# Moving the last query-key projection from the value stage into the first attention head

**Profile.** One profiled execution on the slowest core, in us unless ns is written; L12 is line 12 of the kernel. 1 busy time (PEld: TensorE's weight loads), 2 busy tenths in 40 slices (PEclk: granted clock), 3 DMA queues, 4 the chain that ended last, 5 costly groups with the idle time before them and its releaser, 6 DMA issues.

```text
span 960.7 us, 19299 instructions
## 1 busy us (share of the span) xinstructions
PE 926.2 (96%) x8056; PEld 680.3 (71%) x8056; DVE 701.3 (73%) x1467; ACT 384.1 (40%) x499; POOL 237.1 (25%) x351
## 2 busy tenths in 40 slices
PE   6499999999999999999999999999999999999997
PEld 5377788875567778885547878887555777888643
DVE  5679777757778877757697887776767887774862
ACT  3352477531043357743005337763102434774000
POOL 3610444310001244430000234441001123443000
PEclk9799999999999999999999999999999999999999
DMA  9491000030319000030029700003020900002100
GB/s 259 131 2 1 1 3 2 8 83 1 110 22 2 1 2 3 3 90 1 22 89 24 1 1 2 3 2 90 1 88 18 7 2 1 3 2 64 28 1 22
DMA packets 51225, 28.69 MB, mean 30 GB/s; under 512 B 35137, under 2 KB 47810, under 8 KB 50498
## 3 DMA queue, kind: packets, MB, share of 16 engines
q1 hardware_dynamic: 50994, 27.06, 25.1%
q10 hardware_dynamic: 144, 0.39, 0.1%
HBM read 22.99 MB, written 4.33 MB: 28 GB/s over the span
## 4 chain that ended last, share of the span: by engine, by line
PE 89%; DVE 5%; ACT 2%; issue 2%; POOL 1%; DMA 0%; SPq 0%; DVEq 0%; POOLq 0%
PE PS L1216 23%; PE PS L1116 15%; PE PS L1135 15%; PE PS L1083 8%; PE PS L1056 5%; PE PS L1154 5%; PE PS L1156 5%; PE PS L1155 5%; PE PS L960 4%; DVE v_sb L807 3%; PE PS L977 1%; ACT p_sb L602 1%; POOL v_lo L410 1%; PE PS L992 1%; PE PS L1002 1%
## 5 line engine op out<-in xcount | busy, mean ns | idle before, releaser
L782 DVE CUSTOM_DVE_ANT_0 PS<-PS,causal_row 128x640 f32<-128x640 f32 (+7 forms) x256 | 192.4, 774 | 80.1 <-PE PS L1083 79.7
L1216 PE MATMUL PS<-qk,o_w 128*128 128x512 f32 x512 | 226.7, 594 | 0.1
L602 ACT ACTIVATE p_sb<-PS 128x768 f32<-128x768 f32 (+7 forms) x256 | 155.7, 649 | 160.3 <-PE PS L1116 159.5
L1216 PEld LDWEIGHTS PS<-qk,o_w 128*128 128x128 f32 x512 | 94.6, 190 | 107.5 <-issue 103.3
L807 DVE COPY_PREDICATED v_sb<-p_sb,PS 128x512 f32<-128x512 uint32 x224 | 152.8, 739 | 18.2 <-PE PS L1156 15.4
L1135 PE MATMUL PS<-v_sb,p_sb 128*64 128x65 f32 x4608 | 157.5, 224 | 0.5
L1135 PEld LDWEIGHTS PS<-v_sb,p_sb 128*64 128x64 f32 x4608 | 143.0, 138 | 19.5 <-issue 11.9
L430 POOL TENSOR_SCALAR_AFFINE_SELECT p_sb<-p_sb 128x128 f32<-128x128 f32 x256 | 91.4, 368 | 204.7 <-ACT p_sb L602 202.8
L1116 PE MATMUL PS<-q_hl,k_hh 128*128 128x512 f32 (+3 forms) x384 | 119.1, 364 | 4.6 <-ACT p_sb L602 3.6
L870 DVE SCALAR_TENSOR_TENSOR qk<-k_hh,PS 128x1024 f32<-128x1024 f32 x96 | 112.9, 1216 | 9.0 <-PE PS L1216 6.9
L1116 PE MATMUL PS<-q_hm,k_l 128*128 128x512 f32 (+3 forms) x384 | 108.1, 346 | 0.0
(11 more groups left out here) (139 smaller groups left out, 960.0 us busy)
## 6 DMA issues: line engine op xcount, KB each, us to landing
k_hh<-sel_rows SPq DMA_DIRECT2D x24, 256.0 KB, 4.8
v_lo<-v_lower SPq DMA_DIRECT2D x3, 2048.0 KB, 7.7
x_sb<-x SPq DMA_DIRECT2D x4, 512.0 KB, 3.8
qk<-v_exp SPq DMA_DIRECT2D x1, 2048.0 KB, 11.0
o_w<-o_exp SPq DMA_DIRECT2D x4, 512.0 KB, 13.1
v_lower<-v_lo SPq DMA_DIRECT2D x1, 2048.0 KB, 6.3
q_hl<-sel_rows SPq DMA_DIRECT2D x8, 256.0 KB, 4.2
out<-v_sb SPq DMA_DIRECT2D x4, 512.0 KB, 3.5
```

Of the source, the lines that this page charges most:

```text
L602: nc.scalar.activation(p_sb[:, h % 2, P_AT[j]:P_AT[j + 1]], src, ACT.Exp, scale=SCALE).then_inc(prob_ready, 1)
L782: v.tensor_tensor_reduce(keys_of, keys_of, causal_row[:, N - 128 * (t + 1):N], 1.0, -3e38, ALU.add, ALU.max, m8[:, h % 2, t:t + 1]).then_i ...
L1216: last = mm(bank(i), o_w[:, n, :], z[:, n % Z_SLOTS, i * 512:(i + 1) * 512], start=n == 0, stop=n == HP * E - 1)
```

**Timings so far.**

| What | Value |
|---|---|
| median of 3 runs | 962.48 us (962.21 to 962.5) |
| profiled execution, own time | 962.38 us |
| its span | 960.7 us |
| granted TensorE clock, mean | 0.99 |
| PE busy | 926.2 us (96%) |
| DVE busy | 701.3 us (73%) |
| ACT busy | 384.1 us (40%) |
| POOL busy | 237.1 us (25%) |

**Reference program.**

```python
q = (x @ w_q).reshape(b, n, HEADS, DIM_HEAD).transpose(0, 2, 1, 3)
k = (x @ w_k).reshape(b, n, HEADS, DIM_HEAD).transpose(0, 2, 1, 3)
gates = jax.nn.sigmoid((x @ w_gate).reshape(b, n, HEADS, EXPERTS).transpose(0, 2, 1, 3))
sel = jnp.argmax(gates, axis=-1)
gm = jax.nn.one_hot(sel, EXPERTS, dtype=x.dtype) * gates
values = jnp.einsum('bhne,ehdk,bnd->bhnk', gm, value_experts, x)
sim = jnp.einsum('bhid,bhjd->bhij', q * SCALE, k)
sim = jnp.where(causal_mask, jnp.finfo(sim.dtype).min, sim)
attn = jax.nn.softmax(sim, axis=-1)
out = jnp.einsum('bhij,bhjk->bhik', attn, values)
out = jnp.einsum('bhne,ehkd,bhnk->bhnd', gm, output_experts, out)
return out.sum(axis=1)
```

**Modification.** The last of the eight projections (keys of heads 6 and 7) leaves the value stage. It is made in head 0 instead, in two halves of 512 tokens, each of three matmuls into PSUM bank 0 and a copy by ScalarE. The three other late projections of the value stage move from behind value tiles 15, 26 and 37 to behind 18, 30 and 42. The lower part of h2 is kept in the end of the second half of the probabilities' buffer. The waits and semaphore counts follow.

```diff
 FIRST_ORDER = (
-    ("max", (4,)), ("score", (0, 1)), ("max", (5,)), ("score", (2,)), ("max", (6,)), ("score", (3,)), ("max", (7,)),
-    ("score", (4, 5)), ("row", ()), ("score", (6, 7)),
+    ("max", (4,)), ("score", (0, 1)), ("max", (5,)), ("score", (2,)), ("project", (0,)), ("max", (6,)), ("score", (3,)),
+    ("max", (7,)), ("score", (4,)), ("project", (1,)), ("score", (5,)), ("row", ()), ("score", (6, 7)),
 )
...
-PROJECTED = {2: 2, 5: 3, 15: 4, 26: 5, 37: 6, 46: 7}
+PROJECTED = {2: 2, 5: 3, 18: 4, 30: 5, 42: 6}
...
-        h2T, h2_lo = spare[:, 0:N], p_rounded[:, 0, N:2 * N]
+        h2T, h2_lo = spare[:, 0:N], p_rounded[:, 1, P_AT[T] - N:P_AT[T]]
...
+                def projected_half(i):
+
+                    act.wait_ge(proj_ps, upto(proj_ps, 2 * HP + i))
+                    nc.scalar.activation(qk[:, 1, HP - 1, i * 512:(i + 1) * 512], bank(0), ACT.Copy).then_inc(proj_ready, 1)
+
...
-                act.wait_ge(proj_ready, upto(proj_ready, 2 * HP))
+                act.wait_ge(proj_ready, upto(proj_ready, 2 * HP - 1))
...
+                        if h == 0 and n in (2, 4):
+                            projected_half(n // 4)
...
+            def last_projection(i):
+
+                pe.wait_ge(proj_ready, upto(proj_ready, 2 * HP - 1 + i))
+                for w, h2, start in ((w_hi, h2_hi, True), (w_lo, h2_hi, False), (w_hi, h2_lo, False)):
+                    last = mm(bank(0), w[:, 1, (HP - 1) * 128:HP * 128], h2[:, i * 512:(i + 1) * 512], start=start,
+                              stop=h2 is h2_lo)
+                last.then_inc(proj_ps, 1)
...
                     elif (h, n) == (1, 4):
-                        pe.wait_ge(proj_ready, upto(proj_ready, 2 * HP))
+                        pe.wait_ge(proj_ready, upto(proj_ready, 2 * HP - 1))
...
                         if what == "row":
+                            if h == 0:
+                                pe.wait_ge(proj_ready, upto(proj_ready, 2 * HP + 1))
                             max_row(h + 1)
+                        if what == "project":
+                            last_projection(ns[0])
```

More of the change, by code:

```diff
@@ L161, in adaln_block @@
         mask_ready = sem("mask_ready", 1)
-        proj_ps = sem("proj_ps", 2 * HP)
-        proj_ready = sem("proj_ready", 2 * HP)
+        proj_ps = sem("proj_ps", 2 * HP + 1)
+        proj_ready = sem("proj_ready", 2 * HP + 1)
         val_ps = sem("val_ps", T * E)
```

**Predicted.** TensorE was taken to bound the value stage. A stage gain of 1.5 us less 1.1 us in head 0 gave 0.4 us per batch, 1.6 to 2 us in four batches: 960.6 us, in 958.2 to 963.2.

**After the run.** The kernel needs nearly the same time, 0.17% less.

The changed kernel takes 960.25 us (median of 19 runs) against 962.03 us for the kernel before (19 runs beside them): ratio 0.9983, with a 95% interval of 0.9977 to 0.9989, so 1.8 us or 0.17% less.

What follows compares the result with a forecast made beforehand.

Steps and rivals of the forecast that it cites:

- the stage's gain: Value stage: 1.5 us less per batch, 1.4 from the projection taken out and 0.1 to 0.2 from spreading the others.
- head 0's cost: Head 0: grows by 1.1 us per batch, 0.7 for the first half of the moved projection and 0.4 for the second.
- what leaves the stage is passed on: End of value stage: VectorE's 1.37 us of waits for TensorE let the last pick come about 1.4 us earlier.
- Spreading the other projections removes no work: Value stage: moving the other projections to new places removes no work, yet gains 0.1 to 0.2 us.
- the first half: Head 0, ahead of the fourth score tile: this half of the moved projection costs its full 0.7 us.
- the second 0.13: Head 0, before the sixth score tile: the second half costs 0.4 us, as 0.3 us of it is free.
- The premise that TensorE is full ahead of the fourth score tile: Head 0: TensorE has no idle time there, so the first half of the moved projection costs 0.7 us.
- the copies: Head 0: the two copies of the moved projection's halves fit into ScalarE's idle time.
- the new place of h2's lower part: Moving h2's lower part costs nothing.
- The strongest way to slower: VectorE passes on only 0.8 us, head 0 pays 1.4: four batches lose 2.4 us, 964.9 us; slower by over 0.2%: 0.15.

**Why the prediction was right in the sum and wrong in two of its terms.**

The forecast was 960.6 us and 0.4 us saved per batch; 960.25 us and 0.35 us were measured. It held a saving of over 0.2% likelier (0.46) than one within 0.2% (0.39); the saving was 0.17%. The sum holds because two errors cancelled: the stage's gain was put 0.59 us too high (1.5 against 0.91), and head 0's cost 0.54 us too high (1.1 against 0.56). That they are nearly equal is luck.

**The main cause of the outcome.** A batch gains 0.91 us in the value stage and gives back 0.56 us in head 0. The gain is 1.38 us from the projection that left the stage, less about half a microsecond lost by spreading the other projections. With the last projection moved and the others left in place, the stage takes 56.65 us instead of 58.03 (57.12 with the spreading), and the kernel 957.6 us. With the others spread alone, the stage takes 58.54 us, and the kernel 964.14, 2.1 us more than before. So the measured 1.8 us is a larger gain of the move, 4.5 us by the medians and 3.3 us by the trace (four times 1.38 - 0.56), with part of it undone by the spreading. The two figures differ because the time ahead of the first value tile varies from run to run: it was reached at 49.75 us in the profiled run of the move alone, and at 51.43 in that of the kernel before.

**Right: what leaves the stage is passed on.** The forecast said that VectorE's idle 1.37 us ahead of its solid stretch lets it take all of the 1.40 us. With the move alone the stage fell by 1.38 us. Of VectorE's waits of 0.55, 0.55 and 0.27 us there, the first two are gone in that kernel and 0.21 us of the third is left; the rest of the gain is VectorE's busy time in the stage, 51.21 us instead of 51.44. The opposite, that VectorE swallows half a microsecond at the stage's end, is ruled out by that run. The forecast had the stage start at about 284 us, where its first value matmul starts at 281.59; no term rests on this.

**Wrong: "Spreading the other projections removes no work; I give it 0.1 to 0.2 us".** It loses 0.51 us when done alone. No work changes, but its overlap does. Behind value tile 25 VectorE spends 1.22 us on lower parts of queries. A projection behind tile 26 needs none of the four PSUM banks of the value tiles, and gave TensorE work in that time. Behind tile 30 it no longer does: TensorE runs out of banks, and its weight load waits 0.95 us for a pick. With this one projection put back behind 26 and all else as changed, the stage fell from 57.12 to 56.39 us and the kernel to 957.11. The forecast looked at the end of the stage, and not at what VectorE does at each place that a projection leaves or takes.

**Mis-sized: head 0 grows by 1.1 us.** The step was right in kind: without the matmuls of the halves, copies kept, head 0 is back at 7.53 us from 8.08. Its size was half of that. The exponentials of the second and the fourth score tile start 2.20 us apart before (340.82 to 343.02) and 2.62 after (338.70 to 341.32), those of the fourth and the sixth 1.97 (to 344.99) and 2.10 (to 343.42). So the first half costs 0.42 us, where 0.7 was forecast, and the second 0.13, where 0.4 was. The premise that TensorE is full ahead of the fourth score tile failed: its weight load waited 0.39 us there for an exponential, and 0.51 us ahead of the sixth. The matmul rows show no wait at the fourth tile and 0.32 us at the sixth, as a matmul's modelled end covers a wait behind it in whole or in part: the maximum ahead of the fourth tile is shown as busy for 0.57 us, and takes 0.41 us on the chain of the changed kernel. Of the 0.70 us of each half 0.28 and 0.57 us were hidden, 0.85 in all. In the Trainium skill, Perfetto Trace Analysis, "Identifying the Most-Contended Engine", matmul busy time counts as a poor measure of TensorE's headroom, and weight-load busy time as a better one. This trace agrees: at these two tiles the matmul rows leave 0.32 us free and the weight-load rows 0.90, where 0.85 us found room.

**Right: the copies and the new place of h2's lower part.** The two copies of 0.60 us lie in waits of ScalarE: with the copies alone head 0 is as long as before. The new place of h2's lower part was not tried alone; the stretches outside the stage and head 0 agree to 0.05 us in both traces, so no cost of it shows.

**The strongest way to slower** was that VectorE passes on 0.8 us and head 0 pays 1.4. Neither happened: with the move alone 1.38 us was passed on, and head 0 paid 0.56.

**What to carry to other kernels.**

In this kernel a filler task has a right place: where the engine that empties the buffers turns to a long job of its own, here 1.22 us of VectorE's. Moving it four tiles on, at no change in work, cost 0.77 us at that point, and putting it back made the stage 0.73 us shorter. So when several pieces move in one change, price every place that a piece leaves as well as the one that it takes, and look for the waits in the weight-load rows as well as in the matmul rows. They show the place of a wait better than its price: at weight-load waits of 0.39 and 0.51 us, 0.28 and 0.57 us of work found room.

**What the runs showed of the hardware.**

A score tile behind a wait of TensorE took 0.1 us longer to reach its exponential than the same tile without one: the fourth 1.12 us (341.90 to 343.02) and 1.02 (340.30 to 341.32), the sixth 1.00 (343.99 to 344.99) and 0.90 (342.52 to 343.42). The rows of the first two matmuls of these tiles hold the difference, before:

```profile
341.90 0.68 PE L1116 MATMUL PS<-q_hl,k_hh 128*128 128x384 f32 x2
...
343.99 0.62 PE L1116 MATMUL PS<-q_hl,k_hh 128*128 128x256 f32 x2 [0.32 <-ACT p_sb L602]
```

and in the changed kernel:

```profile
340.30 0.57 PE L1131 MATMUL PS<-q_hl,k_hh 128*128 128x384 f32 x2
...
342.52 0.52 PE L1131 MATMUL PS<-q_hl,k_hh 128*128 128x256 f32 x2
```

Counted from the exponential before it, the fourth tile starts 0.52 us later with a half of the moved projection ahead of it, and the sixth 0.23. So 0.18 and 0.47 us of the 0.70 us of each half fell into time in which the tile could not start, and 0.10 us each came back from the shorter tile. The Trainium skill, TensorE: Matmul & The Clock Gate, "Step-by-step: what each phase is for", says that a matmul overlaps the fill and drain of its neighbours only in a stream, and pays for its own when alone. The traces agree in direction. They leave another cause open: behind a wait the weight load starts with the tile (341.89 and 341.90 us), and without one 0.17 us ahead of it (340.13 and 340.30). No run separates the two. The clock is no part of it: the granted clock is 1.00 in head 0 of both kernels.
